# Keys of the second attention split in pieces between masks, and products without a reader in front of two attentions

**Trace summary.** How to read it: one execution, slowest core, us unless ns; L and a number is a source line. 1 busy time by engine, 2 the same in 40 slices (tenths; PEclk the granted TensorE clock), 3 DMA queues, 4 the chain that set the end, 5 groups by cost and what they waited for, 6 DMA issues and landing times.

```text
span 711.6 us, 11833 instructions
## 1 busy us (share of the span) xinstructions
PE 619.6 (87%) x4348; PEld 278.9 (39%) x4348; DVE 383.2 (54%) x925; ACT 514.1 (72%) x642; POOL 233.4 (33%) x261
## 2 busy tenths in 40 slices
PE   3299899989994789999998989999999998799994
PEld 1123323324432213322211223211367785588882
DVE  2851521585696562452621647700189859787673
ACT  3498789896683699689899998999934553355542
POOL 5452633231133010220300003700046644366663
PEclk9789999999998799999999999999999999999997
DMA  5230011500004400000012450000110000000000
GB/s 160 73 109 2 1 46 37 160 2 1 1 3 103 129 8 1 1 1 1 0 47 71 134 190 1 1 1 1 33 27 1 1 0 1 0 16 15 2 16 15
DMA packets 19349, 25.16 MB, mean 35 GB/s; under 512 B 3352, under 2 KB 10904, under 8 KB 19288
## 3 DMA queue, kind: packets, MB, share of 16 engines
q1 hardware_dynamic: 18424, 23.17, 11.5%
q10 hardware_dynamic: 864, 1.20, 0.7%
HBM read 6.40 MB, written 1.05 MB: 10 GB/s over the span
## 4 chain that ended last, share of the span: by engine, by line
PE 49%; issue 19%; DVE 14%; ACT 12%; POOL 3%; DMA 1%; DVEq 0%; POOLq 0%; ACTq 0%
PE ps L1355 15%; ACT prob L615 11%; PE ps L1330 8%; PE ps L1388 5%; PE ps L1390 4%; PE ps L1389 4%; PE ps L1426 2%; PE ps L1429 2%; PE ps L1427 2%; DVE h L953 2%; PE ps L1433 2%; DVE h L920 2%; PE ps L1252 1%; PE ps L1283 1%; DVE denT L1141 1%
## 5 line engine op out<-in xcount | busy, mean ns | idle before, releaser
L615 ACT ACTIVATE prob<-ps 128x1024 f32<-128x1024 f32 x400 | 382.1, 1033 | 47.0 <-PE ps L1330 46.2
L1355 PE MATMUL ps<-prob,v_cur 128*32 128x256 f32 (+2 forms) x2304 | 237.4, 478 | 10.6 <-issue 8.3
L1330 PE MATMUL ps<-qaug,kaug 64*128 64x512 bf16 (+3 forms) x896 | 156.8, 370 | 45.0 <-DMA qaug<-shT 20.6
L428 POOL TENSOR_TENSOR h_lo<-h,h_hi 128x512 fp32r<-128x512 f32 x78 | 103.1, 1323 | 171.7 <-ACT h_hi L638 131.8
L1330 PEld LDWEIGHTS ps<-qaug,kaug 64*128 64x128 bf16 x896 | 38.7, 93 | 228.5 <-ACT prob L615 170.8
L448 POOL TENSOR_SCALAR_AFFINE_SELECT prob<-prob 128x256 f32<-128x256 f32 x128 | 54.6, 446 | 125.6 <-ACT prob L615 125.3
L631 ACT ACTIVATE gate_act<-ps 128x512 f32<-128x512 f32 x72 | 43.1, 599 | 62.3 <-PE ps L1390 62.2
L1355 PEld LDWEIGHTS ps<-prob,v_cur 128*32 128x32 f32 x2304 | 51.6, 108 | 82.3 <-issue 68.2
L878 DVE COPY o_all<-ps 128x512 f32<-128x512 f32 x19 | 13.1, 691 | 124.9 <-PE ps L1355 124.9
L638 ACT ACTIVATE h_hi<-h 128x512 fp32r<-128x512 f32 x72 | 45.1, 627 | 29.1 <-DVE h L920 23.9
L1388 PE MATMUL ps<-xT_hi,moe_hi 128*128 128x512 f32 x144 | 57.8, 401 | 7.7 <-DVE h L920 7.3
(11 more groups left out here) (169 smaller groups left out, 665.9 us busy)
## 6 DMA issues: line engine op xcount, KB each, us to landing
kaug<-kpart SPq DMA_DIRECT2D x48, 96.0 KB
qaug<-qpart SPq DMA_DIRECT2D x48, 96.0 KB
moe_raw<-in_moe SPq DMA_DIRECT2D x18, 192.0 KB, 4.2
denT<-o_all SPq DMA_DIRECT2D x8, 256.0 KB, 3.4
ctxT<-o_all SPq DMA_DIRECT2D x8, 256.0 KB, 4.2
kaug<-kpart SPq DMA_DIRECT2D x24, 64.0 KB
x<-in_x SPq DMA_DIRECT2D x2, 512.0 KB, 5.7
out<-x SPq DMA_DIRECT2D x4, 256.0 KB, 2.3
```

The source lines that it names most:

```text
L428: nc.gpsimd.tensor_tensor(h_lo[:, r, :], h_32[:, r, :], h_hi[:, r, :].bitcast(F32), ALU.subtract)\
L615: nc.scalar.activation(prob[:, g % RING, :, :], ps[:, 2 * (g % SB):2 * (g % SB) + 2, :], ACT.Exp, scale=SCALE[LAYER[i]]).then_inc(sem("exp ...
L1330: last = nc.tensor.matmul(ps[:, buf + a, col:col + count], kaug[half, p, kt * P:(kt + 1) * P], qaug[half, p, first:first + count], start=T ...
L1355: last = nc.tensor.matmul(ps[j:j + VW, O_BANK, col:col + count], v_cur[:, (PAIRS * i + p) % 3, kt, a, :], prob[:, (BASE[i] + p * n + chunk ...
```

**Old kernel.**

| | before |
|---|---|
| median of 3 runs | 713.41 us (713.31 to 714.65) |
| the profiled execution, its own time | 713.36 us |
| its span in the trace | 711.6 us |
| PE busy | 619.6 us (87%) |
| ACT busy | 514.1 us (72%) |
| DVE busy | 383.2 us (54%) |
| POOL busy | 233.4 us (33%) |
| mean granted TensorE clock | 0.972 |
| chain that ended last | PE 49%, issue 19%, DVE 14%, ACT 12%, POOL 3% |

**Task.**

```python
q, k, v = (heads(x @ W) for W in (Wq, Wk, Wv))        # 16 heads of 8
scores = einsum("bhqd,bhkd->bhqk", q, k)
scores = where(causal, -inf, scores)                  # first attention layer only
attn = softmax(scores * scale)
out = einsum("bhqk,bhkd->bhqd", attn, v) @ Wo + bo
```

**Modification.** The split of the keys of attention 1 becomes a generator with a pause after its first and its second piece; beside the masks of attention 0 its three pieces are started at chunks 37, 40 and 43, where before all three ran at chunk 37. The other attentions' splits still run in a row. On TensorE, products of 256 bf16 columns, whose result nobody reads, are added: 16 as soon as the constants are in; and, in attentions 0 and 2 only, 24 behind the bound's product and 6 behind the reading of the flag.

```diff
--- before.py
+++ after.py
@@ -409,11 +409,17 @@
                 nc.gpsimd.tensor_tensor(rstd, v_eps, minus_half[:, :], ALU.pow).then_inc(sem("rstd_ready"), 1)
 
             def split_k(i):
+                for _ in steps_of_k(i):
+                    pass
+
+            def steps_of_k(i):
 
                 pool.wait_ge(sem("k_high", i), 1)
                 nc.gpsimd.tensor_tensor(rest_k[:, :], k32[:, :], kpart[:, 0, :], ALU.subtract).then_inc(sem("k_step", i), 1)
+                yield
                 pool.wait_ge(sem("k_step", i), 1)
                 nc.gpsimd.tensor_copy(kpart[:, 1, :], rest_k[:, :]).then_inc(sem("k_step", i), 1)
+                yield
                 pool.wait_ge(sem("k_step", i), 2)
                 nc.gpsimd.tensor_tensor(kpart[:, 2, :], rest_k[:, :], kpart[:, 1, :], ALU.subtract).then_inc(sem("k_step", i), 1)
                 pool.wait_ge(sem("k_step", i), 3)
@@ -459,7 +465,8 @@
                         yield 2 + 4 * (2 * b + h)
                         nc.gpsimd.memset(combT[:, b, h * HALF:(h + 1) * HALF].bitcast(F32), 0.0).then_inc(sem("comb_init"), 1)
                 yield PREP[1] + 12
-                split_k(1)
+                for n, _ in enumerate(steps_of_k(1)):
+                    yield PREP[1] + 15 + 3 * n
 
             def beside_second():
                 yield PREP[2] + 6
@@ -1307,11 +1314,23 @@
                 for c in range(NH2):
                     last = nc.tensor.matmul(ps[0:H, BOUND + c, :], selk[:, :], absq_r[:, c * HALF:(c + 1) * HALF], start=True, stop=True)
                 last.then_inc(sem("bound_ps", i), 1)
+                if not CHAINED[i - 1]:
+                    if i:
+                        pe.wait_ge(sem("exp_done"), BASE[i])
+                    stay_busy(24)
                 yield k + FLAG_AT
                 pe.wait_ge(sem("flag_ready", i), 1)
                 loose = pe.value_load(flag[0:1, i:i + 1], min_val=0, max_val=1)
                 with pe.If(loose > 0):
                     true_maximum(i)
+                if not CHAINED[i - 1]:
+                    stay_busy(6)
+
+            def stay_busy(count):
+
+                for _ in range(count):
+                    nc.tensor.matmul(ps[:, 0, :], consts[:, 0:P].bitcast(BF16)[:, 0:P], consts[:, 0:2 * P].bitcast(BF16),
+                                     start=True, stop=True)
 
             def scores(i, k):
                 g = BASE[i] + k
@@ -1550,6 +1569,7 @@
                     transpose_comb(1, h)
 
             pe.wait_ge(sem("consts_loaded"), 16)
+            stay_busy(16)
             pe.wait_ge(sem("attn0_loaded"), 16)
             for _ in prepare(0, 0):
                 pass
```

**Predicted.** The first attention, where the next keys' split falls, was taken as paced by ScalarE's exponentials, about 0.94 us apart. From 713.4 us, 3.1 (split) and 0.6 (products without a reader) were subtracted: 709.7 us, range 707.3 to 712.2 us.

**Effect.** Change in run time: -0.61%.

| | before | after |
|---|---|---|
| median | 713.2 us (6 runs, 712.4 to 714.65) | 709.14 us (6 runs, 707.15 to 710.23) |
| ratio, 95% interval | | 0.9939 (0.9928 to 0.9949) |
| the profiled execution, its own time | 713.36 us | 708.53 us |
| its span in the trace | 711.6 us | 706.8 us |
| mean granted TensorE clock | 0.972 | 0.987 |

The account below looks back on a forecast made before the run.

Parts of the forecast that it names:

- the pieces in a row make masks, values and so scores wait: First attention, 78.83 to 85.24 us: masks queue behind the pieces, TensorE stands 1.75 us, then ScalarE 2.71 us.
- The split was put at 3.1 us: First attention, at the next keys' split: loss about 4 us, about 0.9 us stays, 3.1 us gained with masks between pieces.
- The last piece: GpSimd, first attention: pieces of 1 to 3.1 us mostly fit mask-free chunks; the last may delay a mask some tenths.
- nearly all of it reaches the end: Downstream of the first attention: everything starts from its chunks, so nearly all of the 3.1 us should reach the end.
- the products without a reader: TensorE, two attentions: they can only change the clock; 0.6 us allowed as a mean over both.
- The step that failed: In front of the first attention: 10.68 us idle, clock at half by 26 us; price 1.0 to 1.5 us per attention.
- The 24 products: TensorE behind the bound: they fill perhaps 3 us, about 4 us more stay empty until the flag is ready.
- the clock falls anyway, only later: TensorE, both attentions with added products: the gaps left still let the clock fall, later; hence only 0.6 us allowed.
- The worst case, 715 us: Next attention's VectorE chain absorbs the gain, products hold up the flag before two attentions: about 715 us; chance of slower 0.03.

**Why the prediction was right in the time, and what its parts got wrong.**

The main cause of the measured 4.1 us is the key split: its three pieces no longer hold up the masks that TensorE waits for. In the trace ScalarE's pause falls from 2.71 to 0.60 us, and the stretch from chunk 37 to chunk 50 from 17.13 to 13.90 us, 3.2 us. That stretch is the same, 13.9 us, in every kernel with the pieces between masks, with or without products, and 17.1 to 17.2 us with the pieces in a row. With the middle piece done twice, in a row, it grew by 1.12 us. The second cause is the 16 products ahead of the first transposes: taking them out of the changed kernel cost 1.2 us (710.33 against 709.14 us; 1.8 us by the ratios, each against its own run of the kernel before), adding them to the split alone gained 1.5 us (709.27 against 710.77 us). The span of the traced execution is 4.8 us shorter (706.8 against 711.6 us): 0.5 us up to chunk 37 of attention 0, 3.2 us from there to the end of attention 1, and 1.1 us behind it, of which 0.8 us lie in the first exponentials of attention 2.

- The kernel was forecast at 709.7 us and measured at 709.14 us. That the pieces in a row make masks, values and so scores wait, and that masks between them undo it, was right.
- The split was put at 3.1 us, and the trace shows 3.2. The medians of the runs with the split alone show only 2.2 us (710.77 against 713.01 us). Its trace was already 1.4 us late at chunk 37, up to where it does not differ from the kernel before: 0.9 us of it stood at the first exponential, behind projection products that took 3.78 instead of 2.95 us, and the rest came behind it, where the clock was back near 41.8 instead of 39.6 us. Whether all its runs had this by chance stays open; 3.2 us is inside its interval.
- That the sum came within 0.6 us is in part luck. By the medians the split gave 0.9 us less than the 3.1 us forecast and the products 1.3 us more than the 0.6 us, and the two misses nearly cancel; by the trace, 3.2 us for the split and the 1.9 us that the products gained alone would make 5.1 us, and 4.1 us was measured.
- The last piece was thought to hold up a mask by a few tenths of a microsecond. It did not: GpSimd makes three masks at once behind it, at 87.72 us, but ScalarE runs six exponentials from 85.67 to 91.37 us without a gap, and the product with the values that had waited 1.75 us for a mask waits no more. The 0.60 us that is left of the pause stands where TensorE makes the bound's product (0.64 us at 84.66 us). The dip of the clock behind the pause, to 0.50 from 87.4 to 90.9 us before, is gone too. It goes with the pause: it stands in all three traces with the pieces in a row, also in the one with all the products, and in none of the five with the pieces between masks, also not in the one without any product.
- That nearly all of it reaches the end was right: up to the end of attention 1, 120 us later, the difference stands at 3.2 us in the traces. The rest of the kernel takes 495.0 to 496.1 us in all of them, and what differs there does not go by the split.
- The term that was mis-sized is that of the products without a reader, put at 0.6 us in sum. Alone they gained 1.9 us (711.13 against 713.01 us). The step that failed is the one that looked for their effect only behind the bound. That TensorE could be slow already ahead of the bound was left out of the sum; the profile prints a granted clock of 1.00 there. It was slow: eight transposes took 1.94 us before and 1.06 us after, and the first four projection products 2.95 and 1.98 us. The first product of the projections took 1.22 us and the fourth 0.59 us, and the first change of the clock that the trace records, to 1.00, lies between them, at 15.8 us; with the 16 products ahead it lies at 9.8 us, before the transposes start at 12.0 us. The 1.00 that is printed before that first change is not a measurement. "TensorE: Matmul & The Clock Gate" in the Trainium skill says under "What's actually happening" that "the default state is throttled, and activity releases the throttle"; these durations agree.
- The 24 products were said to fill perhaps 3 us, and described as 256 columns wide. The trace shows 128x512: bf16 takes twice the columns of the f32 slice that it is cast from. They take 5.35 us, 0.22 us each, and leave 3.3 us empty before the 6, not 4.
- That the clock falls anyway, only later, was right for attention 0: near 33.7 instead of 26.0 us, and back near 40.5 instead of 39.6 us. 1.1 of the 1.6 us won at the start were lost again by chunk 37. In attention 2 it fell at 228 us, made the 6 products take 2.50 us instead of 1.47 and put them in front of the scores, and then was back at 231.6 us, 0.6 us into the first exponential. So the first exponential came 0.5 us later behind the end of attention 1 than before, and the tenth 0.8 us earlier. The 24 and the 6 together are worth little: 709.14 us with them and 709.27 us without, a difference that these runs do not resolve. The traces put them at about 0.5 us at the start of attention 2 (28.8 to 29.1 us from the end of attention 1 to the tenth exponential with such products, 29.4 to 29.7 us without), and show no steady gain at the start of attention 0. With 36 and 8 instead the kernel took 707.59 us. That fits with 24 and 6 being too few, but the two intervals overlap (0.9908 to 0.9935, 0.9928 to 0.9949).
- The worst case, 715 us, needed the gain to be absorbed by VectorE's chain in the next attention and the flag to be held up. Neither happened: the stretches behind keep their lengths, and the 24 end 3.3 us ahead of the 6. What did come late were the scores of attention 2, by the 0.5 us that the 6 at the lower clock cost.

**What to carry to other kernels.**

A helper's job that is run in one piece beside a tight producer and consumer can stop both: here a row of 6.4 us cost 3.2 us, and 1.1 us more in the row cost 1.12 us more. It can be cut where the ring has a chunk that needs nothing from that engine. Time the first products of a kernel by their own durations against the same shape later, not by the printed clock: if they are slow, products without a reader while the first loads are in flight can take the slow time over. Here they cost nothing, as they ended 1.2 us before the transposes' data was there (10.8 and 12.0 us). To keep a clock up over a gap, size the products by the measured length of one (0.22 us here, not by its columns in another type), and watch that the last group cannot outlast what it waits beside when it runs at the lower clock.

**What the runs showed of the hardware.**

- The clock falls not only in idle gaps. With 36 and 8 products TensorE is idle for no more than 0.91 us at a time from 20 to 38 us, and still the granted clock goes to 0.50 among the first chunks, where it has only scores to make (busy 0.78 of 2 us at 32 to 34 us).
- The same program meets the clock's changes at another place in each execution. The six runs of the changed kernel go from 707.15 us at a mean clock of 0.990 to 710.23 us at 0.981. The changed kernel and the one with the products alone are the same up to chunk 37, yet in one trace the clock was at half from 33.7 to 40.5 us and chunk 37 started at 77.93 us, in the other from 34.2 to 37.6 us and at 76.75 us. Without the 16 products the first bound starts between 20.89 and 22.22 us in four traces, with them between 19.71 and 19.85 us.
- GpSimd's subtraction of 128x1024 f32 took 2.13 us at 18 us and 3.09 us at 79 us in the same trace, and the one that writes bf16 2.98 and 2.13 us. VectorE worked beside both of the longer ones, but also beside the one of 2.13 us at 18 us, with other operations; what makes the difference wasn't tried.
